# Cross attention's key and value products in row-half pairs, one of them a step earlier

**Profiler page.** One profiled execution on the slowest core, in us unless ns is written; L12 is line 12 of the kernel. 1 busy time (PEld: TensorE's weight loads), 2 busy tenths in 40 slices (PEclk: granted clock), 3 DMA queues, 4 the chain that ended last, 5 costly groups with the idle time before them and its releaser, 6 DMA issues. The chain is left out here.

```text
span 516.8 us, 11948 instructions
## 1 busy us (share of the span) xinstructions
PE 486.8 (94%) x4187; PEld 414.7 (80%) x4196; DVE 345.4 (67%) x735; ACT 317.1 (61%) x770; POOL 161.3 (31%) x189
## 2 busy tenths in 40 slices
PE   7999999999999999999999899999639999999997
PEld 3888888888898888888769877777537888888885
DVE  5777766667744766666658566777474666766766
ACT  3867777778525777777675179899313454454453
POOL 5640000012100000000000187999713476676320
PEclk9999999999999999999999999999858999999999
DMA  9711112211100122120000043442043665656547
GB/s 263 236 27 59 61 61 61 61 61 43 38 24 5 60 62 61 61 61 20 1 1 2 15 149 124 128 157 87 0 164 122 185 182 137 179 162 148 178 115 243
DMA packets 25077, 49.12 MB, mean 95 GB/s; under 512 B 3009, under 2 KB 12242, under 8 KB 25042
## 3 DMA queue, kind: packets, MB, share of 16 engines
q1 hardware_dynamic: 21986, 42.10, 27.1%
q0 software_dynamic: 2304, 6.04, 3.8%
q10 hardware_dynamic: 752, 0.52, 0.4%
HBM read 42.48 MB, written 6.17 MB: 94 GB/s over the span
## 5 line engine op out<-in xcount | busy, mean ns | idle before, releaser
L1073 POOL MEMSET x_v_pad<- 128x1024 f32 x1 | 1.0, 952 | 164.7 <-POOLq L304 164.7
L766 PE MATMUL psum<-a_xt_hi,a_qk_hi 128*128 128x512 f32 x124 | 52.1, 421 | 0.0
L677 DVE COPY a_weights_t<-psum 64x384 f32<-64x384 f32 x32 | 17.9, 560 | 51.0 <-PE psum L905 50.9
L1148 ACT ACTIVATE x_probs<-psum,x_neg_max 128x128 f32<-128x128 f32 x128 | 45.9, 407 | 6.2 <-DVE x_neg_max L1206 6.2
L766 PE MATMUL psum<-a_xt_hi,a_qk_lo 128*128 128x512 f32 x124 | 48.7, 393 | 0.0
L766 PE MATMUL psum<-a_xt_lo,a_qk_hi 128*128 128x512 f32 x124 | 48.3, 390 | 0.0
L1731 ACT ACTIVATE e_inner_hi<-psum 128x512 fp32r<-128x512 f32 x23 | 13.8, 598 | 54.1 <-PE psum L1928 54.1
L1917 PE MATMUL psum<-expert_w_hi,e_x_hi 128*128 x92 | 38.5, 418 | 1.2 <-ACT e_x_hi L1711 1.2
L920 PE MATMUL psum<-a_weights_t,a_v 64*128 64x64 f32 x256 | 35.8, 270 | 4.0 <-issue 2.8
L1847 DVE TENSOR_TENSOR e_inner_lo<-psum,e_inner_hi 128x512 fp32r<-128x512 f32 x23 | 15.9, 691 | 34.8 <-ACT e_inner_hi L1731 34.8
L547 ACT ACTIVATE a_probs<-a_shifted 128x256 f32<-128x256 f32 x32 | 13.4, 418 | 41.6 <-DVE a_shifted L643 41.6
(11 more groups left out here) (268 smaller groups left out, 1513.1 us busy)
## 6 DMA issues: line engine op xcount, KB each, us to landing
x_k_t<-in_expert_wo SPq DMA_DIRECT2D x23, 512.0 KB, 3.8
a_qk_raw<-in_wqk SPq DMA_DIRECT2D x32, 256.0 KB, 2.7
x_xn_t<-in_expert_w SPq DMA_DIRECT2D x14, 512.0 KB, 3.8
a_wv_raw<-in_wv SPq DMA_DIRECT2D x17, 256.0 KB, 2.8
xn_dram<-xn SPq DMA_DIRECT2D x2, 1024.0 KB
x_sb<-in_x SPq DMA_DIRECT2D x2, 512.0 KB, 5.0
x_k_t<-in_wo SPq DMA_DIRECT2D x1, 1024.0 KB, 10.6
x_v<-in_wo SPq DMA_DIRECT2D x1, 1024.0 KB, 12.5
```

What stands on the lines that cost most here:

```text
L677: dve.tensor_copy(weights_t[SEG:P, :, :], t_ps[SEG:P, :, :]).then_inc(wt_ready, 1)
L766: last = pe.matmul(out, pick_l(left[a], k), pick_r(right[b], k), start=start and n == 0, stop=n == 3 * KD - 1, skip_group_check=not start)
L1148: last = act.activation(probs[:, ch, place, :], s_ps[ch][:, place, :], ACT.Exp, bias=neg_max[:, ch, place:place + 1], accum_out=sums[:, b ...
```

**Old kernel.**

| what | before |
|---|---|
| three runs, us | 518.08, 520.34, 527.51 (median 520.34) |
| profiled execution, us | 518.53 (span 516.8, granted clock 0.983) |
| TensorE matmul busy | 486.8 us, 94% of the span |
| ScalarE busy, VectorE busy | 317.1 us (61%), 345.4 us (67%) |
| VectorE's half of a weights copy, 64x384 from PSUM (L677) | 0.56 us mean, 32 times |
| a_wkv load | 128 KB, 4.7 us from issue to landing |
| a_ctx load | 256 KB, 9.0 us from issue to landing |
| all queues, first fortieth of the span | 263 GB/s |

**Reference program.**

```python
x = x + attention(layernorm(x), Wq, Wk, Wv, Wo, betas)     # B=8, S=128, D=256, 16 heads of 128
# cross attention
kv = latent_kv @ Wkv_expand.T            # (8, 128, 64) @ (64, 512)
k, v = jnp.split(kv, 2, axis=-1)
...
x = x + cross(layernorm(x), k, v, ...)
x = x + experts(layernorm(x), ...)
```

**Modification.** The context and its weights are loaded twice, to the lower and to the upper 64 partitions: each half of the batches' context on its own half, and the whole weight matrix on both. Key and value products can then be issued in pairs, one on the lower rows and one on the upper. The order becomes: one value bank alone in the step ahead (after the projection, ahead of the transposes); in the last step one key pair ahead of the transposes, the other key pair behind them, and, behind the near and far products, a pair of value banks and the last value bank alone. Five banks of PSUM are used instead of three (banks 2 and 3, which held scores, are free by then). VectorE copies three banks: the first key bank between adding the memory and its half of the weights copy, the last key bank right after that copy, and one value bank later. ScalarE copies the other five.

```diff
 GH = 2
 NG = H // GH
 LN_EPS = 1e-5
-KV_BANKS = (0, 1, 7)
+KV_BANKS = (7, 0, 1, 2, 3, 0, 1, 7)
+KV_BY_DVE = (1, 4, 5)
 MASKED = -3.0e38
 ATT_SCALE = 1.0 / float(DK) ** 0.5
 
@@ -137,8 +138,8 @@
     def sb(name, shape, dt):
         return c.sb(name, shape, dt, phase)
 
-    ctx_in = sb("a_ctx", [L, B, S], F32)
-    wkv = sb("a_wkv", [L, 2 * D], F32)
+    ctx_in = sb("a_ctx", [2 * L, HB, S], F32)
+    wkv = sb("a_wkv", [2 * L, 2 * D], F32)
     xt_hi = sb("a_xt_hi", [P, KD, B * S], F32R)
     xt_lo = sb("a_xt_lo", [P, KD, B * S], F32R)
     qk_raw = sb("a_qk_raw", [P, 2, 2 * KD * DK], F32)
@@ -216,7 +217,7 @@
     xt_done, xt_hi_ready, xt_lo_ready = sem("xt_done"), sem("xt_hi_ready"), sem("xt_lo_ready")
     qk_loaded = [sem(f"qk_loaded{i}") for i in range(2)]
     wo_loaded, kv_loaded, cross_loaded = sem("wo_loaded"), sem("xkv_loaded"), sem("xw_loaded")
-    kv_done, kv_copied = sem("xkv_done"), sem("xkv_copied")
+    kv_done, kv_by_act, kv_by_dve = sem("xkv_done"), sem("xkv_by_act"), sem("xkv_by_dve")
     var2_ready, std2_ready, ln2_chain = sem("var2_ready"), sem("std2_ready"), sem("ln2_chain")
     xn2_ready = sem("xn2_ready")
     wv_loaded = [sem(f"wv_loaded{i}") for i in range(2)]
@@ -232,6 +233,15 @@
     att_ready, memory_added = sem("att_ready"), sem("memory_added")
     v_done, v_ready = sem("v_done"), sem("v_ready")
     out_done, x_added = sem("out_done"), sem("x_added")
+
+    kv_products = [("v", 0), ("k", 0), ("k", 1), ("k", 2), ("k", 3), ("v", 1), ("v", 3), ("v", 2)]
+
+    def kv_place(n):
+
+        kind, i = kv_products[n]
+        if kind == "v":
+            return c.v[:, 2 * i:2 * i + 2, :].rearrange("p b n -> p (b n)")
+        return c.k_t[:, i // 2, (i % 2) * BANK:(i % 2 + 1) * BANK]
 
     def wo_quarter(q):
 
@@ -436,8 +446,10 @@
 
         @block.scalar
         def _(act):
-            act.dma_start(wkv[:, :], xwkv_t).then_inc(kv_loaded, 16)
-            act.dma_start(ctx_in[:, :, :], ctx_t.rearrange("b l s -> l b s")).then_inc(kv_loaded, 16)
+            for half in range(HALVES):
+                rows = slice(half * L, (half + 1) * L)
+                act.dma_start(wkv[rows, :], xwkv_t).then_inc(kv_loaded, 16)
+                act.dma_start(ctx_in[rows, :, :], ctx_t[half * HB:(half + 1) * HB].rearrange("b l s -> l b s")).then_inc(kv_loaded, 16)
             def std_of(half):
                 some = slice(half * HB, (half + 1) * HB)
                 act.wait_ge(var_ready, half + 1)
@@ -467,11 +479,8 @@
             def cross_copy(some):
 
                 for n in some:
-                    i = n % 4
-                    out = (c.v[:, 2 * i:2 * i + 2, :].rearrange("p b n -> p (b n)") if n >= 4
-                           else c.k_t[:, i // 2, (i % 2) * BANK:(i % 2 + 1) * BANK])
                     act.wait_ge(kv_done, n + 1)
-                    act.activation(out, c.bank[KV_BANKS[n % 3]][:, :], ACT.Copy).then_inc(kv_copied, 1)
+                    act.activation(kv_place(n), c.bank[KV_BANKS[n]][:, :], ACT.Copy).then_inc(kv_by_act, 1)
 
             def evacuate_qk(n):
 
@@ -561,9 +570,9 @@
                 if not s.at(HALVES - 1, H - 1):
                     evacuate_qk(s.n + 1)
                 else:
-                    cross_copy(range(4))
+                    cross_copy((0,))
                     near_weights(s.n)
-                    cross_copy(range(4, 6))
+                    cross_copy((2, 3))
                 if s.follows(2):
 
                     if not s.at(0, 0):
@@ -574,7 +583,7 @@
             head_steps(act, step)
             gate_products(H - 1, HALVES * H - 1)
             split_att(HB)
-            cross_copy(range(6, 8))
+            cross_copy((6, 7))
             split_att(HB + 1)
 
             act.wait_ge(var2_ready, 1)
@@ -673,8 +682,12 @@
                         if b + 1 < HB:
                             split_att(b + 1)
                         add_output(b)
+                if s.at(HALVES - 1, H - 1):
+                    cross_copy(1)
                 dve.wait_ge(t_done, s.n + 1)
                 dve.tensor_copy(weights_t[SEG:P, :, :], t_ps[SEG:P, :, :]).then_inc(wt_ready, 1)
+                if s.at(HALVES - 1, H - 1):
+                    cross_copy(4)
                 if not s.at(HALVES - 1, H - 1):
                     sigma_of(s.n + 1)
 
@@ -686,6 +699,11 @@
                 dve.wait_ge(wv_hi_ready, group + 1)
                 dve.tensor_tensor(wv_lo[:, slot, :, :], wv_raw[:, slot, :, :], wv_hi[:, slot, :, :],
                                   ALU.subtract).then_inc(wv_lo_ready, 1)
+
+            def cross_copy(n):
+
+                dve.wait_ge(kv_done, n + 1)
+                dve.tensor_copy(kv_place(n), c.bank[KV_BANKS[n]][:, :]).then_inc(kv_by_dve, 1)
 
             def add_memory(h, n):
 
@@ -732,6 +750,7 @@
             head_steps(dve, step)
             add_memory(H - 1, HALVES * H - 1)
             split_att(HB)
+            cross_copy(5)
             split_att(HB + 1)
             normalise_for_cross(range(HB), 0)
             for b in range(HB, B):
@@ -839,7 +858,7 @@
 
                         pe.wait_ge(v_ready, H + 2 if half < HALVES - 1 else HALVES * H)
                         if half == HALVES - 1:
-                            pe.wait_ge(kv_copied, 8)
+                            all_copied()
                     if b >= 2:
                         pe.wait_ge(x_added, b - 1)
                     hi, lo = (t[:, b % 2, :].rearrange("p (c n) -> p c n", c=H) for t in (att_hi, att_lo))
@@ -854,22 +873,35 @@
                         last = pe.matmul(o_ps[b % 2], lo[:, i, :], wo_hi[:, i, :], start=False, stop=i == H - 1)
                     last.then_inc(out_done, 1)
 
-            def cross_products(some):
-
-                pe.wait_ge(kv_loaded, 32)
+            def all_copied():
+                pe.wait_ge(kv_by_act, len(kv_products) - len(KV_BY_DVE))
+                pe.wait_ge(kv_by_dve, len(KV_BY_DVE))
+
+            def cross_product(n, part):
+
+                kind, i = kv_products[n]
+                out = c.bank[KV_BANKS[n]]
+                if kind == "k":
+                    rows = slice(i % 2 * L, (i % 2 + 1) * L)
+                    return pe.matmul(out[:, :], wkv[rows, (i // 2) * P:(i // 2 + 1) * P], ctx_in[rows, :, :], start=True, stop=True)
+                rows = slice(i // 2 * L, (i // 2 + 1) * L)
+                return pe.matmul(out[:, part * D:(part + 1) * D], ctx_in[rows, 2 * i % HB + part, :], wkv[rows, D:2 * D],
+                                 start=True, stop=True)
+
+            def cross_alone(n):
+
+                pe.wait_ge(kv_loaded, 64)
                 pe.wait_ge(v_ready, HALVES * H)
-                for n in some:
-                    i = n % 4
-                    if n >= 3:
-                        pe.wait_ge(kv_copied, n - 2)
-                    if n < 4:
-                        last = pe.matmul(c.bank[KV_BANKS[n % 3]][:, :], wkv[:, (i // 2) * P:(i // 2 + 1) * P],
-                                         ctx_in[:, (i % 2) * HB:(i % 2 + 1) * HB, :], start=True, stop=True)
-                    else:
-                        for b in range(2):
-                            last = pe.matmul(c.bank[KV_BANKS[n % 3]][:, b * D:(b + 1) * D], ctx_in[:, 2 * i + b, :],
-                                             wkv[:, D:2 * D], start=True, stop=True)
-                    last.then_inc(kv_done, 1)
+                for part in range(2):
+                    last = cross_product(n, part)
+                last.then_inc(kv_done, 1)
+
+            def cross_pair(n):
+
+                for part in range(2 if kv_products[n][0] == "v" else 1):
+                    low, high = cross_product(n, part), cross_product(n + 1, part)
+                low.then_inc(kv_done, 1)
+                high.then_inc(kv_done, 1)
 
             pe.wait_ge(fills_ready, 1)
             keep_busy(4)
@@ -886,7 +918,7 @@
 
             def step(s):
                 if s.at(HALVES - 1, H - 1):
-                    cross_products(range(4))
+                    cross_pair(1)
                 elif not s.at(HALVES - 1, 0):
                     next_half = s.half + 1 if s.at(s.half, H - 1) else s.half
                     project(s.n + 1, next_half, 1 - s.member, True)
@@ -899,6 +931,8 @@
                         pe.wait_ge(x_added, HB)
                     project_values(s.n + 2, s.half + 1 if s.at(0, H - 2) or s.at(0, H - 1) else s.half,
                                    s.pair + 1, s.member, 1 - s.slot)
+                if s.at(HALVES - 1, H - 2):
+                    cross_alone(0)
                 pe.wait_ge(weights_ready, s.n + 1)
                 flat = weights[:, :, :, :].rearrange("p g j t -> p (g j t)")
                 for n in range(3):
@@ -907,7 +941,7 @@
                 if not s.at(HALVES - 1, H - 1):
                     soft_scores(s.n + 1)
                 else:
-                    cross_products(range(4, 6))
+                    cross_pair(3)
                 pe.wait_ge(wt_ready, s.n + 1)
```

(7 more changed lines are left out.)

**Estimate beforehand.** TensorE's program order in the last head's step was taken as the bound, with bank products ahead of the transposes and near and far products. 520.3 less 2.2, fastest earlier run 518.1, gave 517.5 us likeliest, range 514.8 to 520.5.

**Outcome.** The edit hardly moved the run time (-0.48%).

| what | before | after |
|---|---|---|
| median of 18 runs each, us | 518.93 (517.36 to 527.51) | 516.43 (513.18 to 518.00) |
| ratio, with its 95% interval | | 0.9952 (0.9935 to 0.9970) |
| profiled execution, us | 518.53 (span 516.8) | 516.18 (span 514.4) |
| output product starts (last head's step) | 269.75 | 267.19 |
| next phase's first load is issued | 295.42 | 292.86 |

The kernel became about half a per cent faster: 2.5 us by the medians, 2.56 us at the start of the output product. From there to the next phase's first load it is 25.67 us in both traces, so the gain is made whole before the output and carried through.

The account below looks back on a forecast made before the run.

Parts of the forecast that it names:

- Overlap of row halves: Last head's step: products on opposite row halves overlap, so a pair of key banks takes 0.9 to 1.4 us instead of 1.8.
- The product moved a step ahead: Value product moved into the step ahead: 0.9 us of TensorE, against 0.84 us idle there, counted as 0 to 0.2 us.
- The loads: Two more loads at the start, 128 KB in all, should cost nothing; delaying first tokens or weights was a no-gain risk.
- what held the near and far products: Last head's step: second key pair ends by 264.1 us, near and far products start near 264.0 instead of 266.3.
- That bank copy: VectorE's copy of one bank after adding the memory, ahead of its weights copy: estimated 0.7 us, until 263.2.
- The level: Forecast's starting time 520.3 us, less 2.2; with the fastest run before at 518.1, 517.5 us was called likeliest.

**Why the prediction was right, and where its sizes were off.**

**What made the kernel faster.** In the last head's step TensorE's program order had put four key banks ahead of the transposes and two value banks ahead of the near and far products, and everything up to the output product waited for those: for the near products, which give ScalarE its gate products, until 266.42 us in the kernel before and 263.77 after the change. With the change the transposes start at 262.18 us instead of 264.12 and the output at 267.19 instead of 269.75. From the first near or far product of the step ahead to the output it is 8.20 us instead of 10.70, and the rest of the program moves with it: 516.43 us against 518.93, ratio 0.9952 (0.9935 to 0.9970).

**Both parts of the change shorten that queue, and by the traces neither alone gives all.** With the new order and VectorE's copies but all products one after another on the lower rows, this stretch took 9.22 us, so 1.48 of the 2.50 us remained. With the pairs but the old order and ScalarE copying all eight banks it took 8.55, so 2.15 remained; its run times have the same median as the changed kernel's (516.43 us), so they can't tell the two apart. The two add up to more than the whole, since both shorten the same queue, and once it is short the path waits for VectorE's weights and for the weights copies instead. What the new order and VectorE's copies give each by itself is open.

**Overlap of row halves.** The prediction took from the near and far products that a pair of key banks would take 0.9 to 1.4 us instead of 1.8. It took 1.13 us as the profile times it, and 1.98 without pairing; four key banks in pairs took 1.99 us where they had taken 3.70. The Trainium skill, page "TensorE: Matmul & The Clock Gate", section "The mechanism", says that tiles in different row groups of the array overlap, and these runs agree (1.99 us for what had taken 3.70).

**The product moved a step ahead.** One value bank now stands in the step ahead. It was counted at 0 to 0.2 us, to be swallowed by 0.84 us of idle time. It cost nothing: the near and far products of that step began at 258.99 us instead of 259.05, with 0.17 us of idle time left.

**The loads.** The two additional loads were counted as free, without a row for it. The first layernorm statistics start at 5.21 us instead of 5.26. Over six profiles that start was 5.08 and 5.26 us with single loads and 5.18 to 5.65 with double ones, so a few tenths of a microsecond could hide in the spread; such a cost is neither shown nor excluded.

**The size that was off.** The prediction had the output near 267.5 us, a gain of 2.2 us; it was 267.19, a gain of 2.56. The mis-sized term is what held the near and far products: it let the second key pair run until 264.1 and set them near 264.0. They started at 263.76, right behind VectorE's weights copy, which ended at 263.70 (263.8 had been estimated). The key pair was no longer the bound, but it was close: with VectorE's bank copy moved behind the weights copy the near products started behind the pair, 0.97 us after its start, which in the changed kernel would be 263.63. That bank copy, estimated at 0.7 us, took 0.68; moving it made the path 0.24 us shorter in one trace, so it stayed on the path for a part of its length only. The prediction also set the near and far products of the kernel before at 266.3, one time for both; its trace has the first far products at 265.56 and the first near ones, which the gate products wait for, at 266.42.

**The level.** The forecast started from a median of three runs, 520.3 us. Less 2.2 that is 518.1, and 517.5 was then taken because one run had reached 518.1 before the change: 0.6 us without a step behind it. Eighteen runs put the kernel before at 518.93, 1.4 us below that median. The forecast was 1.1 us too high: 1.4 from the level and 0.3 from the gain, less the 0.6. So a part of its nearness is luck. Its range, 514.8 to 520.5, holds the time without any gain as well; that the mechanism was right is shown by the traces and not by the time.

**What to carry to other kernels.**

In a step where independent work fills a hole, count how much of it stands in program order ahead of the first instruction that the next phase waits for; the hole is as long as the wait for that instruction's operand, and what exceeds it is paid in full. Products with 64 rows of contraction can be issued in pairs on the two row halves, which nearly halves that queue (1.99 us instead of 3.70 here) for a second copy of the operands; then look at once at who empties PSUM, since the copies are the next to stand ahead of something. Half a per cent is smaller than what one profile's span can show here: the changed kernel's own runs spread from 513.18 to 518.00. Compare marks inside the trace, and let repeated runs speak for the time.

**What the runs showed that had not been expected.**

**Taking work away slowed TensorE down.** In a kernel that leaves out the eight banks' products and copies, TensorE's matmuls were busy for 2.41 of the 5 us from 257 to 262, against 4.39 in the changed kernel; the longest gap between them ahead of the fall was 1.61 us. The granted clock then was 0.89 from 262 to 263 and 0.50 (1.2 of 2.4 GHz) from 263 to 272, where the changed kernel had 1.00 from 255 to 271. Two rows of that trace's output product, before and after the clock came back:

```profile
272.54 0.41 PE L859 MATMUL psum<-a_wo_hi,a_att_hi 128*128 128x256 f32 x1
...
273.23 0.28 PE L859 MATMUL psum<-a_wo_hi,a_att_hi 128*128 128x256 f32 x1
```

From the output's start to the next phase's first load it then took 27.99 us (267.71 to 295.70) instead of 25.67, and that load came 0.28 us later than in the kernel before, although less work was done. The Trainium skill says on the page "TensorE: Matmul & The Clock Gate", section "What's actually happening", that the array's clock is set by how busy TensorE has been recently, 1.2 GHz being the idle state and 2.4 the busy one. The granted clock of this run agrees: it fell to 0.50 right after the emptier stretch. A single trace shows it, so how often the clock falls there is open.

**Products started out of program order.** With the new order but the key products on the lower rows alone, the first far product, on the upper rows and behind the key products in the program, started at 263.72 us, and rows of the key products started after it at 263.74 and 264.17. The kernel before did so too. There two value banks (L870) stand ahead of the far products (L920) and the near ones (L923):

```profile
265.56 0.43 PE L920 MATMUL psum<-a_weights_t,a_v 64*128 64x64 f32 x2
...
265.77 0.59 PE L870 MATMUL psum<-a_wkv,a_ctx 64*128 64x256 f32 x2
...
266.42 0.71 PE L923 MATMUL psum<-a_weights_t,a_v 64*128 64x128 f32 x6
```

The first far products start ahead of the last value products, while the first near products, on the same lower rows as the value products, start behind them. The Trainium skill, page "TensorE: Matmul & The Clock Gate", section "The mechanism", says that matmuls start in program order; by the starts in these two traces, those on different row halves need not.
